# VectorE makes all low parts, the first stage has a new order, and the tail loads the experts' results plainly and adds them on VectorE

**Profile.** How to read it: one execution, slowest core, us unless ns; L and a number is a source line. 1 busy time by engine, 2 the same in 40 slices (tenths; PEclk the granted TensorE clock), 3 DMA queues, 4 the chain that set the end, 5 groups by cost and what they waited for, 6 DMA issues and landing times. The chain is left out here.

```text
span 928.4 us, 26887 instructions
## 1 busy us (share of the span) xinstructions
PE 830.5 (89%) x8382; PEld 765.7 (82%) x8382; DVE 632.3 (68%) x2155; ACT 518.4 (56%) x1357; POOL 596.0 (64%) x698
## 2 busy tenths in 40 slices
PE   4868956999999977999999999986989999999895
PEld 3757956899999976888888888865889999999795
DVE  3886754777787554778888888764466777777243
ACT  4653531566666535777767768663423666666221
POOL 4888675476767524776899988873330766767440
PEclk9998987999999997999999999998999999999998
DMA  6846223355454354245437323236114455554799
GB/s 187 228 137 199 71 87 127 84 136 134 133 134 133 90 88 65 37 50 105 104 72 150 93 59 99 86 95 207 56 47 134 127 173 159 155 168 112 125 195 248
DMA packets 79542, 113.50 MB, mean 122 GB/s; under 512 B 9488, under 2 KB 67696, under 8 KB 78256
## 3 DMA queue, kind: packets, MB, share of 16 engines
q0 software_dynamic: 34208, 56.65, 26.0%
q1 hardware_dynamic: 45200, 55.13, 21.3%
HBM read 59.49 MB, written 52.26 MB: 120 GB/s over the span
## 5 line engine op out<-in xcount | busy, mean ns | idle before, releaser
L969 POOL DMA_INDIRECT expert_out<-MEM,YIDX x142 | 147.0, 1035 | 98.6 <-ACT MEM L1109 96.5
L1527 PE MATMUL PSA<-EGUh,MEMR 128*128 x568 | 172.3, 345 | 4.2 <-DVE MEMR L1308 2.9
L935 POOL DMA_INDIRECT expert_rows<-MEM,POSU x128 | 128.4, 1003 | 64.8 <-issue 31.3
L1470 PE MATMUL PSA<-MEMR,SGUh 128*128 128x256 f32 x720 | 155.4, 300 | 2.9 <-DVE SGUl L1176 1.8
L1470 PEld LDWEIGHTS PSA<-MEMR,SGUh 128*128 128x128 f32 x720 | 122.2, 195 | 5.1 <-issue 2.6
L1077 ACT ACTIVATE MEM<-PSA 128x256 f32<-128x256 f32 (+1 forms) x96 | 36.6, 382 | 141.8 <-PE PSA L1470 83.2
L1527 PEld LDWEIGHTS PSA<-EGUh,MEMR 128*128 128x128 f32 x568 | 102.8, 188 | 6.6 <-issue 5.9
L1470 PE MATMUL PSA<-MEMR,SGUl 128*128 128x256 f32 x360 | 106.2, 295 | 0.0
L1485 PE MATMUL PSA<-SDh,MEMR 128*128 128x256 f32 (+1 forms) x384 | 88.1, 294 | 17.1 <-DVE MEMR L1250 10.2
L1241 DVE TENSOR_TENSOR MEM<-PSA,MEM 128x256 f32<-128x256 f32 (+1 forms) x96 | 40.4, 420 | 78.9 <-ACT MEM L1077 72.8
L1527 PE MATMUL PSA<-EGUl,MEMR 128*128 x284 | 91.4, 322 | 0.0
(11 more groups left out here) (177 smaller groups left out, 2413.6 us busy)
## 6 DMA issues: line engine op xcount, KB each, us to landing
MEM<-expert_rows SPq DMA_DIRECT2D x142, 130.0 KB
X<-expert_out POOLq DMA_DIRECT2D x32, 512.0 KB, 6.7
rows_turned<-EGUl SPq DMA_DIRECT2D x7, 1024.0 KB, 5.7
MEMR<-rows_turned SPq DMA_DIRECT2D x14, 512.0 KB, 5.7
X<-in_L_attn_x SPq DMA_DIRECT2D x8, 512.0 KB, 5.1
X<-in_L_attn_bo POOLq DMA_DIRECT2D x8, 512.0 KB, 9.1
out<-X SPq DMA_DIRECT2D x8, 512.0 KB, 4.9
expert_rows<-FILL SPq DMA_DIRECT2D x30, 130.0 KB
```

The source lines that it names most:

```text
L935: pool.indirect_dma_start(out=rows_d[n.f], out_offset=bass.IndirectOffsetOnAxis(ap=POSU[:, k, i:i + 1], axis=0), in_=XN[n.xn][:, c, :], in ...
L969: pool.indirect_dma_start(out=y_d[f], out_offset=bass.IndirectOffsetOnAxis(ap=YIDX[:, j % 8:j % 8 + 1], axis=0), in_=YS[j % 3], in_offset= ...
L1470: last = mm(t[0:h, w * HALF:(w + 1) * HALF], SGU[b][:, w, k, j * P:j * P + h], XT[slot][a][:, k, hf * HALF:(hf + 1) * HALF], start=i == 0, ...
L1527: last = mm(t[:, 0:2 * HE], XGR[j % 2][a][:, k, :], EGU[b][:, bass.ds(e, 1), k, :], start=i == 0, stop=i == 3 * KD - 1)
```

**Old kernel.**

| what | value |
|---|---|
| time, median of 3 runs | 933.34 us (931.37 to 934.43) |
| profiled execution: its own time, its span | 930.09 us, 928.4 us |
| busy: TensorE matmul, VectorE, ScalarE, GpSimd | 89%, 68%, 56%, 64% of the span |
| granted TensorE clock, mean | 0.959 of full speed |
| HBM read and written | 59.49 MB and 52.26 MB |

**Task.**

```python
def _L0_ffn_ref(x, gate_w, w_gate, w_up, w_down, shgate_w, shw_gate, shw_up, shw_down):
    E, K = (8, 2)                       # 8 experts, the 2 best of each token
    H, HS = (176, 352)                  # hidden width of an expert, of the shared FFN
    xf = x.reshape(-1, d)
    logits = jnp.einsum('td,ed->te', xf, gate_w)
    probs = jax.nn.softmax(logits, axis=-1)
    weights, indices = jax.lax.top_k(probs, K)
    weights = weights / weights.sum(-1, keepdims=True)
    combine = jnp.einsum('tk,tke->te', weights, jax.nn.one_hot(indices, E))
    g = jnp.einsum('td,edh->teh', xf, w_gate)
    u = jnp.einsum('td,edh->teh', xf, w_up)
    h = jax.nn.silu(g) * u
    out = jnp.einsum('teh,ehd,te->td', h, w_down, combine)
    sgate = jax.nn.sigmoid(xf @ shgate_w)[:, None]
    sh = jax.nn.silu(xf @ shw_gate) * (xf @ shw_up) @ shw_down
    return out + sgate * sh
...
x = L0_attn_x
x = x + 0.5 * _L0_ffn_ref(_layernorm(x), ...)
x = x + _L0_attn_ref(_layernorm(x), ...)
x = x + 0.5 * _L0_ffn_ref(_layernorm(x), ...)
```

**Patch.** VectorE makes all low parts: GpSimd's `split` and `hidden` are gone, and one semaphore replaces the two that counted low parts. The table `FEED` has new numbers, so the steps of the first stage stand in another order on all engines. In the tail, SyncE loads the experts' results of each group with one plain transfer of 1 MB (both results of each row) into SBUF that the experts' weights and other data held, in the order `RESULTS`, and VectorE adds them to X in two steps for each group, placed between the units by `TAIL`. The last four groups are stored in halves, each right after its shared FFN is added. The transfers that add stay in the attention, for the first FFN.

```diff
-FEED = dict(split=-1.62, split_every=0.28, stats=-2.91, power=-2.74, scale=-2.4, half=0.03, xt=-2.05, xt_copy=-2.09, xt_low=-2.06, gap=0.13,
-            rout=-1.57, rout_copy=-1.55, rturn=-1.36, top=-1.41, top_tanh=-0.81, rank=-0.71, place=-0.78, scatter=-0.45, every=0.2, unit=-1.37,
-            unit_every=0.22, table=3.74, ends=-3.71, slots=-1.85, blank=-1.74, fixed=3.74, low_share=0.51, held=0.21, held_every=0.22)
+FEED = dict(split=-1.732, split_every=0.287, stats=-3.076, power=-2.485, scale=-2.37, half=0.01, xt=-2.073, xt_copy=-2.09, xt_low=-2.06, gap=0.281, rout=-1.491,
+            rout_copy=-1.55, rturn=-1.3, top=-1.386, top_tanh=-0.91, rank=-0.71, place=-0.739, scatter=-0.415, every=0.2, unit=-1.254, unit_every=0.276,
+            table=3.74, ends=-4.472, slots=-1.883, blank=-1.74, fixed=3.74, held=0.886, held_every=0.187)
...
+TAIL = (2, 6, 8, 9, 12, 14, 15, 18)
+RESULTS = (3, 0, 1, 4, 7, 5, 2, 6)
...
         if j == 2:
             self.add("shared_add", f, g, hf, m)
+            if f == 1 and g in LATE:
+                assert ("result_sum", (g,)) in self.steps
+                self.add("store_half", g, hf)
...
         self.experts(1, late[:OVER])
-        self.sums(1, LATE + EARLY)
-        for g in EARLY:
-            self.add("store", g)
-        for s in late[OVER:]:
+        for g in RESULTS:
+            self.add("result_load", g)
+        rest, sums = late[OVER:], list(RESULTS)
+        for k, s in enumerate(rest):
+            while sums and k >= TAIL[NG - len(sums)]:
+                self.result(sums.pop(0))
             s()
         self.flush()
-        for g in LATE:
+
+    def result(self, g):
+        self.add("result_sum", g)
+        if g in EARLY:
             self.add("store", g)
...
+        RW2 = 2 * GT * D
+        spare = [w[:, :, :, :].rearrange("p e k n -> p (e k n)")[:, a:a + RW2].bitcast(F32) for w in EGU for a in (0, RW2)]
+        spare += [w[:, :, :].rearrange("p e d -> p (e d)")[:, 0:RW2].bitcast(F32) for w in ED] + [MEM[:, 0:RW2], MEM[:, ZN:ZN + RW2]]
+        RESULT = [m.rearrange("p (t k d) -> p t k d", t=GT, k=2) for m in spare]
...
-        DVE_PIECES = (0, 1)
-
-        def low_engine(k, i):
-            return "dve" if k in DVE_PIECES or pieces[k][1][i][3] is ER else "pool"
...
+            def result_load(g):
+                if g == RESULTS[0]:
+                    for y in range(3):
+                        sp.wait_ge(s_ys[y], y_stores(1, y))
+                sp.dma_start(RESULT[g], y_view[1][:, g * GT:(g + 1) * GT, :, :]).then_inc(s_yl[g], 16)
+
             def store(g):
-                sp.wait_ge(s_sum[g], 64)
-                if g in LATE:
-                    sp.wait_ge(s_out, LATE.index(g) + 1)
+                sp.wait_ge(s_out, out_turn[g] + 1)
                 sp.dma_start(o_view[:, g], X[:, g * GT:(g + 1) * GT, :]).then_inc(s_store, 16)
 
+            def store_half(g, hf):
+                i = 2 * hf
+                sp.wait_ge(s_out, out_turn[g, hf] + 1)
+                sp.dma_start(o_view[:, g, i:i + 2], X[:, g * GT + i:g * GT + i + 2, :]).then_inc(s_store, 16)
...
         @block.gpsimd
...
-            def split(k):
-                stage = STG[k % 2]
-                for i, (rows, a, b, W, which) in enumerate(pieces[k][1]):
-                    if low_engine(k, i) != "pool":
-                        continue
-                    hi, lo = targets(W, which)
-                    pool.wait_ge(s_whi, high_by(k) + i + 1)
-                    nc.gpsimd.tensor_tensor(lo, stage[0:rows, a:b], hi.bitcast(F32), ALU.subtract).then_inc(s_wlo[k % 2], 1)
...
-            def hidden(m, j):
-                h = HJ[j]
-                if plan.low[m] != "pool":
-                    return
-                pool.wait_ge(s_hh, m + 1)
-                if m >= 3:
-                    pool.wait_ge(s_dn, m - 2)
-                nc.gpsimd.tensor_tensor(HL[m % 3][0:h, :], TH[m % 2][0:h, :], HH[m % 3][0:h, :].bitcast(F32), ALU.subtract).then_inc(s_hl, 1)
...
         @block.vector
...
             def hidden(m, j):
-                if plan.low[m] != "dve":
-                    return
                 h = HJ[j]
                 dve.wait_ge(s_hh, m + 1)
                 if m >= 3:
                     dve.wait_ge(s_dn, m - 2)
-                v.tensor_tensor(HL[m % 3][0:h, :], TH[m % 2][0:h, :], HH[m % 3][0:h, :].bitcast(F32), ALU.subtract).then_inc(s_hv, 1)
+                v.tensor_tensor(HL[m % 3][0:h, :], TH[m % 2][0:h, :], HH[m % 3][0:h, :].bitcast(F32), ALU.subtract).then_inc(s_hl, 1)
 
             def shared_add(f, g, hf, m):
                 i = g * GT + 2 * hf
                 dve.wait_ge(s_dn, m + 1)
                 dve.wait_ge(s_wt, f * NG + g + 1)
-                if f == 1 and g in LATE:
-                    dve.wait_ge(s_sum[g], 64)
...
+            def result_sum(g):
+                x = X[:, g * GT:(g + 1) * GT, :]
+                dve.wait_ge(s_yl[g], 16)
+                settle()
+                for k in range(2):
+                    if k:
+                        settle()
+                    v.tensor_tensor(x, RESULT[g][:, :, k, :], x, ALU.add)
+
             def store(g):
-                if g in EARLY:
-                    return
+                settle()
+                v.sem_inc(s_out, 1)
+
+            def store_half(g, hf):
                 settle()
                 v.sem_inc(s_out, 1)
```

More of the change, by code:

```diff
@@ L148, in __init__ @@
         self.scored = 0
-        self.units, self.low, self.low_on = 0, [], "pool"
+        self.units = 0
         self.downs = 0
@@ L220, in unit @@
         self.unit_key.append(("gu", f, g, hf, j))
-        self.low.append(self.low_on)
         if self.pending:
@@ L291, in stage @@
         late = [s for g in LATE for s in self.shared(1, g)]
-        self.low_on = "dve"
         self.experts(1, late[:OVER])
-        self.sums(1, LATE + EARLY)
-        for g in EARLY:
-            self.add("store", g)
-        for s in late[OVER:]:
+        for g in RESULTS:
[4 more added lines that the diff above has]
+                self.result(sums.pop(0))
             s()
         self.flush()
-        for g in LATE:
+    def result(self, g):
+        self.add("result_sum", g)
+        if g in EARLY:
             self.add("store", g)
@@ L357, in first @@
         for at, _, step in sorted(items, key=lambda x: x[:2]):
-            m = self.units
-            self.low_on = "dve" if int((m + 1) * w["low_share"]) > int(m * w["low_share"]) else "pool"
             step()
-        self.low_on = "dve"
     def attention(self, fill):
@@ L647, in build @@
         s_gap, s_e2, s_hot = sem("gap"), sem("top2_tanh"), sem("members")
-        s_th, s_hh, s_hl, s_hv, s_dn = sem("gate_tanh"), sem("hidden_high"), sem("hidden_low"), sem("hidden_low_vector"), sem("down_done")
+        s_th, s_hh, s_hl, s_dn = sem("gate_tanh"), sem("hidden_high"), sem("hidden_low"), sem("down_done")
         s_pos, s_ends, s_slots, s_eid = sem("rows_ready"), sem("expert_ends"), sem("slots_ready"), sem("expert_ids")
@@ L653, in build @@
         s_sum = [sem(f"sum{g}") for g in range(NG)]
+        s_yl = [sem(f"results{g}_loaded") for g in range(NG)]
         s_boa = [sem(f"bo_added{g}") for g in range(NG)]
@@ L768, in routed @@
             return sum(n.kind == "F" for n in norms[:r])
-        def lows(engine, m):
-            return plan.low[:m].count(engine)
         def low_done(eng, m):
-            eng.wait_ge(s_hl if plan.low[m] == "pool" else s_hv, lows(plan.low[m], m) + 1)
+            eng.wait_ge(s_hl, m + 1)
+        out_turn = {}
+        for name, a in plan.steps:
+            if name in ("store", "store_half"):
+                out_turn[a if name == "store_half" else a[0]] = len(out_turn)
         def y_stores(f, k):
@@ L872, in lows_load @@
                 sp.dma_start(LOWS.bitcast(F32), lows_d).then_inc(s_lows, 16)
+            def result_load(g):
[3 more added lines that the diff above has]
+                sp.dma_start(RESULT[g], y_view[1][:, g * GT:(g + 1) * GT, :, :]).then_inc(s_yl[g], 16)
             def store(g):
-                sp.wait_ge(s_sum[g], 64)
-                if g in LATE:
-                    sp.wait_ge(s_out, LATE.index(g) + 1)
+                sp.wait_ge(s_out, out_turn[g] + 1)
                 sp.dma_start(o_view[:, g], X[:, g * GT:(g + 1) * GT, :]).then_inc(s_store, 16)
-            run(plan, {"load": load, "fixed": fixed, "ends": ends, "fetch": fetch, "store": store, "xt_store": xt_store, "xt_load": xt_load, "lows_store": lows_store, "lows_load": lows_load})
-            sp.wait_ge(s_store, 16 * NG)
+            def store_half(g, hf):
+                i = 2 * hf
+                sp.wait_ge(s_out, out_turn[g, hf] + 1)
+                sp.dma_start(o_view[:, g, i:i + 2], X[:, g * GT + i:g * GT + i + 2, :]).then_inc(s_store, 16)
+            run(plan, {"load": load, "fixed": fixed, "ends": ends, "fetch": fetch, "store": store, "xt_store": xt_store, "xt_load": xt_load, "lows_store": lows_store, "lows_load": lows_load,
```

(15 more changed lines are left out.)

**Outcome.** Change in run time: -1.4%.

The changed kernel takes 920.01 us (median, 916.91 to 923.39) against 933.03 us for the kernel before beside it: a ratio of 0.9864, 95% interval 0.9843 to 0.9884, some 13 us faster.

What follows compares the result with a forecast made beforehand. The prediction saw VectorE nearly full and GpSimd's waiting holding up scatters in the first stage, and transfer waits and the final store in the tail: 933.3 - 5 - 7 = 921 us, range 911 to 932 us.

Steps and rivals of the forecast that it cites:

- 5 us won in the first stage: First stage, 125 to 150 us: about 5 of the 12 us that TensorE lacks there counted as won.
- 7 us in the tail: Tail: TensorE's 4.5 us stop removed and 3.5 us saved at the final store, less 1 us of stalls.
- The forecast's reason within the first stage: First stage, GpSimd: waiting 11.7 us for ScalarE behind twelve hidden low parts held scatters in line; last rows should come earlier.
- The idle time that the forecast pointed at: Between 125 and 150 us: TensorE works only 13.0 us and lacks 12 us, about 5 of them counted as won.
- the strongest way for the forecast to fail: VectorE, nearly full from 25 to 75 us, delays routing and shared units some 15 us: 941 us; chance of slower 0.13.
- About 20 us of new work: VectorE: estimated cost of all the low parts it takes over, the four large weight splits being 6.5 us of it.
- 4.5 us of TensorE's waiting: Tail: TensorE stands still 4.5 us as the shared add waits for a transfer; plain loads queued at once should remove this.
- 1 us for VectorE's adds: Tail: stalls charged for VectorE's adds of the experts' results, about 19 us in all, placed between units.
- as forecast (1.2 us): Tail: each of VectorE's adds, 1024 wide, should take 1.2 us by the split's rate.
- half the bytes of one store: End of the tail: the final store ends 8.5 us after the chain's last piece begins; half the bytes should save about 3.5 us.

**Why the forecast was right, and where its reasons were not.**

The forecast was 921 us from 933, with 5 us won in the first stage and 7 us in the tail; measured were 920.0 us. The sum was right, in part by luck: both terms were mis-sized, in opposite directions. About 8 us come from the first stage (924.6 us against 932.8 with that part alone) and about 5 us from the tail (928.0 against 932.8 with that part alone; the forecast's 7 us lie at the edge of what its interval allows).

**The main cause is that the weights' low parts left GpSimd.** With these ten subtractions alone on VectorE, one line of the program, the kernel took 919.7 us against 928.4 (ratio 0.9894, 0.9867 to 0.9922). The last scatter of the first stage was issued at 146.0 us instead of 156.9 us. Moving the hidden low parts as well added nothing that can be measured (0.9918, 0.9892 to 0.9944), and the new order by itself won nothing (1.0012, 0.9990 to 1.0034).

**The forecast's reason within the first stage did not carry the gain.** It held that GpSimd's hidden low parts, with 11.7 us of waiting for ScalarE behind twelve of them, kept the scatters in line. With the weights' part alone moved, GpSimd waited even longer for its hidden low parts (21.8 us against 13.7) and the gain was complete; what moving the hidden low parts alone would win was not run. A large split took 3.19 us on GpSimd and 1.62 us on VectorE. SyncE's loads of the weights had waited 22.7 us for GpSimd's splits; the waits of that queue fell from 42.3 to 31.0 us in all, and the last split began 6.3 us earlier. GpSimd also got 21.7 us free for its scatters, and VectorE's steps, those that normalize and pick the experts among them, were held up less (below). Which of these, the earlier weights, the free time or the undisturbed VectorE, carries the gain was not separated.

**The idle time that the forecast pointed at was not where the gain was.** It counted 5 of the 12 us that TensorE lacked between 125 and 150 us. With the weights' part moved, TensorE worked 12.1 us there instead of 13.0, and the kernel was 8.7 us faster; with the hidden low parts moved as well it worked 14.1 us there, and the kernel was 7.8 us faster. With the new order alone it worked 20.2 us there, and the kernel was no faster. A gap that another order can move elsewhere measures nothing by itself. The mark that followed the time was the issue of the last scatter: 156.9 us before, 146.0 and 149.5 us in the two faster kernels, 159.6 us with the order alone.

**VectorE did not fill up**, which was the strongest way for the forecast to fail (941 us). About 20 us of new work was forecast for an engine that was over 85% busy where the weights are split; 18.5 us came. In the first 175 us its busy time went from 111.8 us to 113.6 us with all low parts moved and nothing else changed. The work that came was nearly paid for by instructions of VectorE that GpSimd's subtractions no longer held up. Groups of lines of the kernel before, 0 to 150 us:

```profile
L1250 DVE TENSOR_TENSOR MEMR<-MEM,MEMR 128x256 fp32r<-128x256 f32 x10 | 8.4, 836 | 0.0
L1250 DVE TENSOR_TENSOR MEMR<-MEM,MEMR 96x256 fp32r<-96x256 f32 x4 | 4.6, 1149 | 0.0
L1176 DVE TENSOR_TENSOR ER<-MEM,ER 48x512 fp32r<-48x512 f32 x4 | 4.4, 1102 | 0.1
```

The same groups with only the weights' low parts moved:

```profile
L1250 DVE TENSOR_TENSOR MEMR<-MEM,MEMR 128x256 fp32r<-128x256 f32 x10 | 4.1, 413 | 0.0
L1176 DVE TENSOR_TENSOR ER<-MEM,ER 48x512 fp32r<-48x512 f32 x4 | 2.8, 695 | 0.1
L1250 DVE TENSOR_TENSOR MEMR<-MEM,MEMR 96x256 fp32r<-96x256 f32 x4 | 1.7, 414 | 0.0
```

These 18 subtractions cost VectorE 17.4 us beside GpSimd's splits and 8.6 us without them. The means hide that four of them carry the difference: they took 2.43, 2.61, 3.37 and 2.35 us, each beside a split on GpSimd and ending 0.3 to 0.6 us after it, while the other 14 took the usual 0.41 or 0.69 us. VectorE in the kernel before (start, length), two held up and one not:

```profile
36.97 2.61 DVE L1250 TENSOR_TENSOR MEMR<-MEM,MEMR 128x256 fp32r<-128x256 f32 x1
...
45.18 3.37 DVE L1250 TENSOR_TENSOR MEMR<-MEM,MEMR 96x256 fp32r<-96x256 f32 x1
...
55.99 0.41 DVE L1250 TENSOR_TENSOR MEMR<-MEM,MEMR 128x256 fp32r<-128x256 f32 x1
```

GpSimd's splits beside the first two:

```profile
36.08 3.22 POOL L900 TENSOR_TENSOR EGUl<-MEM,EGUh 128x1408 fp32r<-128x1408 f32 x1
...
45.09 3.16 POOL L900 TENSOR_TENSOR EGUl<-MEM,EGUh 128x1408 fp32r<-128x1408 f32 x1
```

GpSimd still made its hidden low parts with only the weights' moved, but none ran beside any of the 18. The 8.8 us that came back stand against 11.1 us for the ten subtractions it took over (6.5 + 2.7 + 1.9 us). Short VectorE instructions had been held up too. Over the first 176 us of the trace of before, 13 instructions of VectorE, these four among them, took over 0.15 us more than the median of their line and shape, 18.3 us more in all, each beside a subtraction on GpSimd. With all low parts moved there were none, and the work taken over was 18.5 us (11.1 us, and 7.4 us for 18 hidden low parts).

**In the tail, the stall was not won.** The forecast took 4.5 us of TensorE's waiting as gone and charged 1 us for VectorE's adds. With the tail alone changed, TensorE still waited 4.7 us for VectorE. An add took 1.23 us, as forecast (1.2 us), but sixteen of them raised VectorE's busy time in the tail from 24.6 to 44.0 us, and it became the slow engine: ScalarE waited 29.8 us for its low parts, where it had waited 8.3 us. The charge should have been as large as the stall.

**The last store was worth more than forecast, for another reason.** The forecast had half the bytes of one store, 3.5 us. In the old tail all four late groups, 2 MB, were stored after the last add, 8.1 us before the end; in the new one a quarter of a megabyte is left, and the end comes 2.8 us after the add: 5.3 us won. With the four stores put back behind the last add, and all else as changed, the end took 8.0 us again. By the medians that run lost only about 2 us (ratio 0.9888, 0.9866 to 0.9910, against 0.9864, 0.9843 to 0.9884 for the whole change), which is not clear of the noise. Up to the last add it took 56.1 us, against 58.9 us with the halves, but with the old tail that part took 56.2 us in a run beside it and 57.2 to 58.4 us in the others. Whether storing in halves costs something before the last add stays open.

**What to carry to other kernels.**

An operation that is off the critical engine can still be worth moving for what it does to its neighbours: here VectorE took over work at 85% load and was hardly busier, because the engine it relieved had been slowing it down. Look for a line with a few instructions far above its median, see what ran beside them, and price a move by that excess as well as by the work moved. Idle time of the main engine in one stretch is no measure of a gain until a later mark, such as the last transfer of the stage, moves with it; and before a last transfer is priced by its size, count what else is issued with it.

**What the runs showed of the hardware that was not expected.**

- A VectorE subtraction with both inputs in SBUF that ran beside a 128x1408 subtraction on GpSimd (3.2 us) ended 0.3 us after it: 2.43 and 2.61 us for 128x256 and 3.37 us for 96x256, where both shapes take 0.41 us otherwise. The Trainium skill, page "SBUF — State Buffer", section "Who interferes with whom", says that a VectorE instruction with two SBUF inputs contends with a GpSimd instruction that reads SBUF; the traces agree, with these numbers. A 128x4 instruction of VectorE with one input was held up as well, 2.54 us instead of 0.17, beside a 128x768 subtraction on GpSimd.
- The same 128x1408 subtraction took 3.19 us on GpSimd and 1.62 us on VectorE, a factor of 1.97. The Trainium skill, page "Trainium Architecture — The Big Picture", section "The five engines, in one table", calls streaming elementwise work on GpSimd 2 times slower; the traces agree.
- With the transfer engines fully busy, the tail's adding transfers (1 KB rows) moved about 195 GB/s, and the plain loads of the same results (2 KB rows) about 385 GB/s. Row length, adding and the engine that issues them changed together, so the runs do not say which makes the difference.
